# GpSimd's loads for attention in pieces behind each quarter, in an eight-core attention and FFN kernel

### What is the reference?

```python
def attn(x, W_w, W_b, proj_w, proj_b, ln_g, ln_b, rpb):     # x: [b, 2048, 1024], 16 heads of 64
    q, k, v = heads_of(x @ W_w.T + W_b)
    a = einsum('bhqd,bhkd->bhqk', q, k) / sqrt(1024)
    a = where(causal, -inf, a) + rpb[rel_idx].transpose(2, 0, 1)   # a bias by head and distance
    o = einsum('bhqk,bhkd->bhqd', softmax(a), v)
    return layernorm(x + o @ proj_w.T + proj_b) * ln_g + ln_b

def ffn(x, w_gate, w_up, w_down):          # bitlinear: rows to int8 levels, weights to -1, 0, 1
    return bitlinear(silu(bitlinear(x, w_gate)) * bitlinear(x, w_up), w_down)

x = x + layernorm(attn(layernorm(x)))
x = x + layernorm(ffn(layernorm(x)))
```

### What was edited?

The q and k weights of a pair are loaded in four pieces of 128 KB (destination), one behind each quarter of the pair two ahead of use, rather than whole a pair earlier. The two bias tables come behind the first and second quarter of the pair before, the projection weights in eight pieces behind the quarters of pairs 1 and 2. TensorE waits for all pieces of its pair before it begins `small`.

```diff
-            def load_qk(hp):
-                E.dma_start(out=wqk_bf[:, hp % 2, :, :, :].rearrange("p a b c -> p (a b c)"), in_=wqk[hp, :, :]
-                            ).then_inc(l_wqk[hp % 2], 16)
-
-            def load_bias(hp):
-                for s in range(2):
+            def load_qk(hp, quarters=(0, 1, 2, 3)):
+                for i in quarters:
+                    E.dma_start(out=wqk_bf[:, hp % 2, i // 2, 4 * (i % 2):4 * (i % 2) + 4, :].rearrange("p a b -> p (a b)"),
+                                in_=wqk[hp, :, i * 512:(i + 1) * 512]).then_inc(l_wqk[hp % 2], 16)
+
+            def load_bias(hp, heads=(0, 1)):
+                for s in heads:
                     E.dma_start(out=w2[64 * s:64 * s + 64, hp % 2, :],
                                 in_=AP(rpb_dram.tensor, (2 * hp + s) * R + S - 128, [[1, 64], [1, S + 64]])
                                 ).then_inc(l_w2[hp % 2], 16)
+
+            def load_proj(hp):
+                E.dma_start(out=wproj_bf[:, hp, :], in_=wprojT[hp * 128:(hp + 1) * 128, :]).then_inc(l_wp, 16)
...
             load_qk(2)
-            E.dma_start(out=wproj_bf[:], in_=AP(wprojT.tensor, 0, [[D, 128], [128 * D, 8], [1, D]])).then_inc(l_wp, 16)
             for hp in range(NP):
                 for qd in range(4):
...
                     normalize(4 * hp + qd)
-                    if qd == 1 and hp >= 1 and hp + 1 < NP:
+                    if 1 <= hp and hp + 1 < NP and qd == 2:
                         mask_bias(hp + 1)
-                if hp + 2 < NP:
-                    E.wait_ge(t_s, PER_PAIR * (hp + 1))
-                    load_bias(hp + 2)
-                if hp + 3 < NP:
-                    E.wait_ge(t_sm, small_done(hp + 1, 3))
-                    load_qk(hp + 3)
+                    if 1 <= hp and hp + 2 < NP:
+                        if qd == 0:
+                            E.wait_ge(t_sm, small_done(hp, 3))
+                        load_qk(hp + 2, (qd,))
+                    if 1 <= hp and hp + 1 < NP and qd < 2:
+                        if qd == 0:
+                            E.wait_ge(t_s, PER_PAIR * hp)
+                        load_bias(hp + 1, (qd,))
+                    if hp in (1, 2):
+                        load_proj(4 * (hp - 1) + qd)
...
-                E.wait_ge(l_wqk[a % 2], 16 * (a // 2 + 1))
+                E.wait_ge(l_wqk[a % 2], 64 * (a // 2 + 1))
...
-                        E.wait_ge(l_wp, 16)
+                        E.wait_ge(l_wp, 16 * NP)
```

### What does the profiler show before the change?

The page is one execution under the profiler, slowest core; times in us unless marked ns, Lnnn a source line. Parts: engine busy times, 40 slices in busy tenths (PEclk is TensorE's granted clock), DMA queues, the critical chain, the costliest instruction groups (busy, mean ns, idle before and its releaser), DMA issues.

```text
span 1263.1 us, 26882 instructions; the slowest of 8 cores (1246.7 to 1263.1 us)
## 1 busy us (share of the span) xinstructions
PE 1168.8 (93%) x9298; PEld 568.9 (45%) x9350; DVE 744.4 (59%) x1138; ACT 592.2 (47%) x775; POOL 232.7 (18%) x354
## 2 busy tenths in 40 slices
PE   1999989899899988999999999999999999999985
PEld 0444445455455554444444444444444444444432
DVE  3564667555564774746656756665765675566531
ACT  1474878788789887631332233133133223323320
POOL 4331021010211112200220221221121022112101
PEclk9999999999999999999999999999999999999997
DMA  9999899985999888315547556455655745655464
GB/s 212 291 286 169 253 258 314 267 251 159 267 270 252 259 249 256 102 34 142 134 126 190 135 123 178 139 137 141 161 132 133 191 127 143 158 148 139 114 167 133
DMA packets 199810, 231.79 MB, mean 184 GB/s; under 512 B 92144, under 2 KB 166000, under 8 KB 199680
## 3 DMA queue, kind: packets, MB, share of 16 engines
q1 hardware_dynamic: 193104, 210.88, 60.2%
q0 software_dynamic: 5520, 14.99, 6.8%
q10 hardware_dynamic: 1056, 4.19, 0.9%
HBM read 200.85 MB, written 16.91 MB: 172 GB/s over the span
## 4 chain that ended last, share of the span: by engine, by line
PE 71%; DMA 19%; DVE 5%; issue 3%; ACT 1%; SPq 1%; POOL 1%; DVEq 0%; POOLq 0%; ACTq 0%
PE ps_g L813 16%; PE ps_u L816 16%; PE ps_dn L845 16%; DMA chunk<-wgT 7%; PE ring L697 4%; PE ps_pj L779 4%; DMA x_sb<-x 3%; PE ps_v L679 3%; DMA chunk_more<-wgT 3%; DMA chunk<-wuT 3%; PE ps_o L750 3%; PE ps_den L753 2%; PE ring L726 2%; PE ring L736 2%; DMA chunk_more<-wuT 2%
## 5 line engine op out<-in xcount | busy, mean ns | idle before, releaser
L1219 ACT ACTIVATE p_sb<-ring 128x1024 bf16<-128x1024 f32 (+1 forms) x320 | 262.7, 911 | 70.4 <-PE ring L736 58.7
L813 PE MATMUL ps_g<-wg_sb,xq_fm 128*128 128x512 fp8e4 x1024 | 241.9, 379 | 2.9 <-DVE gu L1031 2.7
L816 PE MATMUL ps_u<-wu_sb,xq_fm 128*128 128x512 fp8e4 x1024 | 241.9, 379 | 0.0
L1267 ACT ACTIVATE g_act<-ps_g,rsg 128x512 bf16<-128x512 f32 x128 | 87.0, 682 | 297.0 <-PE ps_u L816 291.4
L845 PE MATMUL ps_dn<-wd_sb,gq_fm 128*128 128x512 fp8e4 x960 | 221.9, 379 | 1.3 <-ACT ob L1284 1.3
L1031 DVE TENSOR_TENSOR gu<-g_act,ps_u 128x512 f32<-128x512 bf16 x128 | 87.6, 684 | 204.1 <-ACT g_act L1267 203.7
L750 PE MATMUL ps_o<-p_sb,v_sb 64*64 64x512 bf16 (+3 forms) x1280 | 186.7, 353 | 13.6 <-issue 9.7
L753 PE MATMUL ps_den<-p_sb,ones_bf 64*64 64x512 bf16 (+3 forms) x1280 | 185.0, 352 | 7.2 <-issue 5.3
L813 PEld LDWEIGHTS ps_g<-wg_sb,xq_fm 128*128 128x128 bf16 x1024 | 99.6, 98 | 124.7 <-issue 6.1
L816 PEld LDWEIGHTS ps_u<-wu_sb,xq_fm 128*128 128x128 bf16 x1024 | 100.2, 98 | 120.8
L845 PEld LDWEIGHTS ps_dn<-wd_sb,gq_fm 128*128 128x128 bf16 x960 | 93.8, 98 | 114.8 <-issue 1.8
(11 more groups left out here) (135 smaller groups left out, 1245.7 us busy)
## 6 DMA issues: line engine op xcount, KB each, us to landing
wd_sb<-wd_q SPq DMA_DIRECT2D x126, 512.0 KB, 4.6
chunk<-wgT SPq DMA_DIRECT2D x37, 512.0 KB, 6.1
chunk<-wuT SPq DMA_DIRECT2D x28, 512.0 KB, 6.3
chunk_more<-wuT SPq DMA_DIRECT2D x28, 512.0 KB, 6.3
chunk_more<-wdT SPq DMA_DIRECT2D x24, 512.0 KB, 6.3
chunk_more<-wgT SPq DMA_DIRECT2D x21, 512.0 KB, 6.7
chunk<-wdT SPq DMA_DIRECT2D x20, 512.0 KB, 9.3
x_sb<-x SPq DMA_DIRECT2D x16, 512.0 KB, 11.6
```

Source lines behind the costliest of these rows:

```text
L813: E.matmul(ps_g[k % 2][:], xq_fm[:, t % 2, kc, :], wg_sb[:, kc, k * 512:(k + 1) * 512], start=(kc == 0), stop=(kc == 7))
L816: mm = E.matmul(ps_u[k % 2][:], xq_fm[:, t % 2, kc, :], wu_sb[:, kc, k * 512:(k + 1) * 512], start=(kc == 0), stop=(kc == 7))
L1219: E.activation(p_sb[:, gg % 4, :, 0:n], ring[RING[("scores", gg)]][:, :, 0:n], AF.Exp, scale=1.0).then_inc(a_exp, 1)
L1267: E.activation(g_act[:, k % 2, :], ps_g[k % 2][:], AF.Silu, scale=rsg[:, t:t + 1]).then_inc(a_silu, 1)
```

### How long did it take before?

| | before |
|---|---|
| median of 3 runs (lowest, highest) | 1268.48 us (1266.97, 1270.0) |
| the profiled execution's own time; its span | 1264.71 us; 1263.1 us |
| spans of the 8 cores | 1246.7 to 1263.1 us |
| busy in the span: TensorE, VectorE, ScalarE, GpSimd | 93%, 59%, 47%, 18% |
| chain that ended last: TensorE, DMA, VectorE | 71%, 19%, 5% |
| GpSimd idle before `normalize`, in all 32 | 334.9 us |

### What was predicted before the run?

It took TensorE to bound the attention stage, with the weight stream filling the DMA engines beside it. Five waits of 2.5 us add 12.5 us, other terms zero: 1268.5 + 12.5 = 1281 us, range 1270 to 1294.

### Did it help?

The edit cost 3.1% of the run time.

The changed kernel takes 1.0307 times the time before (95% interval 1.0239 to 1.0376), about 39 us more. The median of its four runs is 1318.81 us (1306.04 to 1340.8); two of the four were disturbed by a low clock on one die and are left out of the ratio, the other two took 1306.04 and 1314.48 us. The profiled execution took 1306.04 us with a span of 1304.5 us.

What follows compares the result with a forecast made beforehand.

Steps and rivals of the forecast that it cites:

- That the fourth piece comes too late, at five boundaries: Attention: next pair's first projection waits for the q and k piece issued after the last normalization; five boundaries, 12.5 us.
- The rival, that a small piece lands within the 3.2 us of room: Pair boundaries in attention: nothing waits, time 1268 us, not slower; chances 0.07 faster, 0.10 within 0.2%.
- 3.2 us of room: At the boundary shown, time from the normalization's end at 219.4 us to the projection's begin at 222.55.
- How long one wait is: TensorE at each boundary: the fourth piece lands in an estimated 5.7 us against 3.2 us of room, so 2.5 us.
- The lower bound: Landing of a fourth piece: at least some 4 us, from a quarter of the bytes of the 13.3 us load.
- That nothing else is added by a wait: Attention: TensorE can't win the waits back and the weight stream moves with it; nothing added beyond 12.5 us.
- That moving bias and projection loads costs zero: Bias loads still two quarters before use, projection weights moved into pairs 1 and 2 where the stream has slack: zero.
- That the start doesn't matter: Ahead of attention: the forecast counted no term for a later start.

### Why the prediction named the cause and missed the size

**What happened.** The change costs about 39 us (ratio 1.0307). The largest part is that TensorE's first q and k projection of a pair waits for a fourth piece of weights that GpSimd issues only 2.0 to 3.9 us before it is wanted: 25.4 us of waits in the mean of the cores, at five boundaries. With the fourth piece issued one quarter earlier, and all else of the change kept, those waits were 0 and the ratio was 1.0144: about 21 us came back. The other 18 us come from the spreading itself: the loads behind each quarter make TensorE's own code arrive late (its gaps over 1 us were 29.2 us in that kernel, 14.1 before), the clock drops behind such gaps, and attention starts 4 us later.

**That the fourth piece comes too late, at five boundaries.** Right. TensorE waited exactly five times, on every core, and the kernel before with only the q and k part of the change took 1.0248 times as long, about 31 us more. The direction, slower, followed from this. The rival, that a small piece lands within the 3.2 us of room, came true at none of the 40 waits: the quickest piece took 5.1 us.

**How long one wait is.** This term was mis-sized: 2.5 us taken (a landing of 5.7 us less 3.2 us of room), 5.1 measured (25.4 us over 5). Both parts were off. The landing of the fourth pieces was 7.4 us in the mean of the 8 cores, and the room 2.6 us. The forecast had 5.7 us between a lower bound of some 4 us, reckoned from the whole load's 13.3, and a bias load's 8.8. The lower bound was the poor one: no fourth piece landed in less than 5.1 us, and on the slowest core all pieces had a median of 8.5 us, where a bias load of 264 KB, about twice the bytes, took 8.9. So beside the weight stream (DMA share 0.80 to 0.98 in the windows around the piece at 404 us) fewer bytes landed little sooner. The Trainium skill, "DMA: Bandwidth & Descriptors", section "Anatomy of one DMA — SWDGE (gpsimd) path", fits 2.0 us plus bytes over 436 GB/s; for a piece's 256 KB read this is an estimate of 2.6 us, by which almost nothing would have waited. The trace has 7.4 under load, and the measurement decides.

**That nothing else is added by a wait.** Wrong. Where TensorE was idle from 408 to 412 us, the granted clock was 0.68 and then 0.50 in the next 4 us, and behind another of the five waits 16 matmuls took 5.77 us that take 3.61 elsewhere. Beside the waits and the code gaps, attention grew by 7 us. With 18 matmuls of no use put ahead of each wait, these 7 us were gone: 391 us of attention remained beside waits, matmuls of no use and code gaps, as before the change. Yet the whole kernel was not faster (1.0327), since the code gaps grew by 4.6 us and the added matmuls took the place of the waits. The Trainium skill, "TensorE: Matmul & The Clock Gate", section "What's actually happening", names two states of the clock gate, 1.2 and 2.4 GHz; the trace agrees, it shows only 0.5 and 1.0 as levels, and values between are means over a window.

**That moving bias and projection loads costs zero.** Wrong. Nothing waited for these loads, as the forecast said, but they alone cost 8 us (1.0065, interval 1.0032 to 1.0098). The forecast asked who waits for the data and whether the weight stream had room; it didn't ask who else uses the DMA engines. TensorE's code does: all 328 of its unexplained gaps over 1 us, on 8 cores of five kernels, ended within 1.7 us behind the end of a 16 KB packet of the instruction queue, and where the trace is complete they stand whole multiples of 256 instructions apart in TensorE's program. Per such packet the gap was 0.15 us before the change while GpSimd's queue was inactive and 0.75 while it was active, and the change raised the active share of the time from 0.26 to 0.47. Two added loads behind each quarter that nothing reads, in the kernel before, brought the gaps from 14.1 to 31.5 us, so the loads are a cause and not only a companion. The Trainium skill, "DMA: Bandwidth & Descriptors", section "Queues, rings and completion order", says that each DMA engine goes round between the queues that have work, a packet at a time. A third busy queue ahead of the code would fit that; which packets stood ahead of the late ones isn't in these readings, so this link is argued, not shown.

**That the start doesn't matter.** It wasn't in the sum. The first pair's weights are four pieces too, the values' weights queue behind them, and TensorE waits 3 to 7 us for them, where it waited at most 1.5 us before; attention starts 4.2 us later. The kernel before with only this split, at the old times, starts it 4.3 us later and runs attention in the same time (404.6 and 404.8 us).

**Where the 39 us are.** About 21 for the late fourth piece, 8 for biases and projection weights, and so some 10 for the rest of the q and k pieces, of which about 4 are the start. This takes the parts to add up, which the runs bear out only to within several us. The waits in the changed kernel also hide part of the code gaps: its gaps are 16.8 us, and grow to 29.2 when the waits are removed. In the profiled executions this takes back half of the 25.4 us of waits: attention gained 14 us by the earlier piece. So the waits alone, the first explanation tried, are not nearly the whole loss.

### What carries over to other kernels?

A load in pieces is as late as its last piece: put the issue of the last piece, plus its landing time, beside the first use, and take the landing from a row of a load of like size in that stretch instead of scaling by bytes. Loads moved "off the path" can still delay the code of the engine that bounds the kernel, so look at its gaps called "issue" in both traces. Before counting a wait as the price of a change, look at what it hides: without the five waits here the code gaps grew by 12 us.

### What did the runs show of the hardware that was not expected?

TensorE's code arrives in 16 KB packets of 256 instructions, one about each 8 to 9 us of attention, among the DMA traffic of the data: late code cost 14 us of 405 even before the change, and single gaps reached 7.3 us with the change less its late piece and 8.2 us with added idle loads. With the DMA share at 0.95 or more, a packet of code cost 0.25 us while GpSimd's load queue was inactive and 0.80 while it was active (kernel before). GpSimd's 128 KB loads took 8.5 us to land in the median beside the weight stream, against 8.9 for 264 KB.
